# Graph layer with experts and layer norm: rows of x in the order of partitions, expert weights laid out by partition

### What does this kernel compute?

```python
scores = x.mean(axis=1) @ router_w + router_b
top1 = jnp.argmax(scores, axis=-1)
support = jnp.einsum('bnh,bhk->bnk', x, expert_w[top1])
out = jnp.einsum('bnm,bmk->bnk', adj, support)
# mean and var of out per feature over all batches of one expert (segment sums)
y = (out - m) * inv * bn_gamma[top1] + bn_beta[top1]
return layernorm(x + relu(y), axis=-1)          # over the 512 features of a row
```

### What was edited?

The x tiles of the row stage are loaded, and the results stored, with rows 4p to 4p + 3 on partition p, 8 KB per partition in one piece, where four rows 128 apart, of 2 KB each, were four pieces. For this the output rows must leave the turn in that order: the host permutes the columns of the transposed adjacency, so that column c * 128 + p belongs to node 4p + c. The last three batches are still stored chunk by chunk, now with a stride of 8 KB between the 2 KB pieces in DRAM. The host also lays the weights out so that the four pieces of a partition follow each other, and their load is 8 KB per partition. Nothing on the compute engines is changed.

```diff
-    w_v = w.rearrange("e (c p) k -> e p c k", p=P)
-    x_rows = x.rearrange("b (c p) h -> b p c h", p=P)
-    out_rows = out.rearrange("b (c p) h -> b p c h", p=P)
+    out_by4 = out.rearrange("b (p c) h -> b p (c h)", c=C)
...
             def load_rows(j, q):
-                sp.dma_start(slot(X0 + j).rearrange("p (c h) -> p c h", c=C),
-                             x_rows[bass.ds(j, 1)].rearrange("b p c h -> (b p) c h")).then_inc(loaded_row[q], 16)
+                sp.dma_start(slot(X0 + j), x_by4[bass.ds(j, 1)].rearrange("b p f -> (b p) f")).then_inc(loaded_row[q], 16)
 
             def store_rows(j):
...
-                sp.dma_start(out_rows[bass.ds(j, 1)].rearrange("b p c h -> (b p) c h"),
-                             slot(X0 + j).rearrange("p (c h) -> p c h", c=C)).then_inc(stored, 16)
+                sp.dma_start(out_by4[bass.ds(j, 1)].rearrange("b p f -> (b p) f"), slot(X0 + j)).then_inc(stored, 16)
...
-                    sp.dma_start(out_rows[j, :, c, :], slot(X0 + j, c)).then_inc(stored, 16)
+                    sp.dma_start(out_by4[j, :, c * H:(c + 1) * H], slot(X0 + j, c)).then_inc(stored, 16)
...
-                pool.dma_start(slot(w_stage_last if last else w_stage).rearrange("p (c k) -> p c k", c=C),
-                               w_v[bass.ds(e, 1)].rearrange("e p c k -> (e p) c k")).then_inc(loaded_w_last if last else loaded_w, 16)
+                pool.dma_start(slot(w_stage_last if last else w_stage),
+                               w[bass.ds(e, 1)].rearrange("e p f -> (e p) f")).then_inc(loaded_w_last if last else loaded_w, 16)
...
-        "adj_t": np.ascontiguousarray(np.swapaxes(adj, 1, 2)),
-        "w": np.ascontiguousarray(L0_gnn_expert_w),
+        "adj_t": np.ascontiguousarray(np.transpose(np.reshape(adj, (len(adj), 128, -1, H)), (0, 3, 2, 1))).reshape(np.shape(adj)),
+        "w": np.ascontiguousarray(np.transpose(np.reshape(L0_gnn_expert_w, (E, H // 128, 128, H)), (0, 2, 1, 3))).reshape(E, 128, -1),
```

### What does the profiler show before the change?

How to read it: one execution, slowest core, us unless ns; L and a number is a source line. 1 busy time by engine, 2 the same in 40 slices (tenths; PEclk the granted TensorE clock), 3 DMA queues, 4 the chain that set the end, 5 groups by cost and what they waited for, 6 DMA issues and landing times.

```text
span 451.3 us, 7016 instructions
## 1 busy us (share of the span) xinstructions
PE 402.1 (89%) x1890; PEld 334.5 (74%) x1890; DVE 359.1 (80%) x821; ACT 241.5 (54%) x488; POOL 139.2 (31%) x166
## 2 busy tenths in 40 slices
PE   7879999999999999999999999999999995575620
PEld 6658888888888888888888888888888885464520
DVE  4887977786968787878778787878784689999992
ACT  4534363645454545454545454545452527999992
POOL 3453404040404040404040403031200008999940
PEclk9989999999999999999999999999999999969785
DMA  7743625343433435252525252525202778899998
GB/s 225 241 163 124 273 97 184 105 175 116 163 137 142 155 123 179 100 186 93 186 93 186 93 186 93 186 93 186 93 6 93 282 259 292 283 389 408 408 407 339
DMA packets 28315, 85.07 MB, mean 189 GB/s; under 512 B 2064, under 2 KB 2064, under 8 KB 24592
## 3 DMA queue, kind: packets, MB, share of 16 engines
q1 hardware_dynamic: 23952, 68.18, 42.0%
q0 software_dynamic: 4352, 16.78, 10.7%
HBM read 68.18 MB, written 16.78 MB: 188 GB/s over the span
## 4 chain that ended last, share of the span: by engine, by line
PE 77%; DVE 10%; issue 4%; POOL 3%; DMA 2%; ACT 1%; DVEq 1%; POOLq 0%; SPq 0%
PE bank L743 25%; PE bank L745 25%; PE bank L744 25%; DVE arena L699 4%; POOL arena L317 3%; DVE arena L712 2%; DVE xlo L497 1%; PE bank L853 1%; DMA arena<-x_dram 1%; DVE alo L497 1%; DMA arena<-adj_t_dram 1%; PE bank L750 0%; DVE arena L642 0%; ACT router_w_rows L468 0%; DVEq L699 0%
## 5 line engine op out<-in xcount | busy, mean ns | idle before, releaser
L743 PE MATMUL bank<-ahi,xhi 128*128 128x512 f32 x256 | 102.4, 400 | 5.5 <-DVE alo L497 3.3
L745 PE MATMUL bank<-ahi,xlo 128*128 128x512 f32 x256 | 100.6, 393 | 0.0
L744 PE MATMUL bank<-alo,xhi 128*128 128x512 f32 x256 | 100.3, 392 | 0.0
L743 PE MATMUL bank<-thi,whi 128*128 128x512 f32 x240 | 93.4, 389 | 0.0
L745 PE MATMUL bank<-thi,wlo 128*128 128x512 f32 x240 | 93.4, 389 | 0.0
L744 PE MATMUL bank<-tlo,whi 128*128 128x512 f32 x240 | 93.4, 389 | 0.0
L267 POOL DMA_DIRECT2D arena<-w_dram x16 | 12.4, 776 | 245.1 <-issue 245.1
L384 ACT ACTIVATE thi<-bank 128x512 fp32r<-128x512 f32 x64 | 38.0, 597 | 76.0 <-PE bank L745 75.4
L374 ACT ACTIVATE whi<-arena 128x512 fp32r<-128x512 f32 x60 | 32.9, 620 | 68.6 <-DMA arena<-w_dram 68.6
L529 DVE TENSOR_TENSOR tlo<-bank,thi 128x512 fp32r<-128x512 f32 x64 | 43.8, 687 | 32.0 <-ACT thi L384 32.0
L497 DVE TENSOR_TENSOR xlo<-arena,xhi 128x512 fp32r<-128x512 f32 x64 | 43.8, 740 | 24.3 <-ACT xhi L352 19.3
(11 more groups left out here) (90 smaller groups left out, 539.3 us busy)
## 6 DMA issues: line engine op xcount, KB each, us to landing
arena<-x_dram SPq DMA_DIRECT2D x30, 1024.0 KB, 5.5
arena<-w_dram POOLq DMA_DIRECT2D x16, 1024.0 KB, 5.8
arena<-adj_t_dram SPq DMA_DIRECT2D x14, 1024.0 KB, 4.8
out_dram<-arena SPq DMA_DIRECT2D x13, 1024.0 KB, 11.1
out_dram<-arena SPq DMA_DIRECT2D x12, 256.0 KB, 4.9
arena<-x_dram SPq DMA_DIRECT2D x8, 256.0 KB, 5.5
arena<-adj_t_dram SPq DMA_DIRECT2D x8, 256.0 KB, 5.7
router_w_rows<-router_wt_dram SPq DMA_DIRECT2D x1, 1024.0 KB, 7.2
```

The costliest lines, as they stand in the source:

```text
L743: nc.tensor.matmul(dst, shi, mhi, start=start, stop=False)
L744: nc.tensor.matmul(dst, shi, mlo, start=False, stop=False)
L745: return nc.tensor.matmul(dst, slo, mhi, start=False, stop=stop)
```

### How long did it take before?

| what | value |
|---|---|
| median of 3 runs | 453.48 us (453.33 to 453.81) |
| profiled execution, its own time | 453.12 us |
| its span | 451.3 us |
| TensorE busy | 402.1 us (89%) |
| VectorE busy | 359.1 us (80%) |
| ScalarE busy | 241.5 us (54%) |
| GpSimd busy | 139.2 us (31%) |
| DMA, mean over the span | 85.07 MB in 28315 packets, 189 GB/s |

### What did the forecast say?

The prediction took the backlog of transfers, ending after VectorE's chain, as the bound. Gains of about 1.1, 0.3 and about 0.4 us summed to 1.8 us, giving 451.7 us, range 449.7 to 453.8 us.

### What happened to the run time?

New time over old: 0.9952, so close to no change.

| what | before | after |
|---|---|---|
| median, the two kernels timed together | 453.40 us (452.94 to 453.81, 6 runs) | 451.02 us (450.37 to 451.75, 6 runs) |
| ratio to before, 95% interval | | 0.9952 [0.9942, 0.9962] |
| profiled execution, its own time | 453.12 us | 451.50 us |
| its span | 451.3 us | 449.7 us |
| DMA packets for 85.07 MB | 28315 | 15131 |

The account below looks back on a forecast made before the run.

Parts of the forecast that it names:

- What bounds the end: End of the row stage: VectorE's chain and the transfers run side by side, and the backlog of transfers ends last.
- The weights count 0 us: Main loop: expert weights arrive in larger pieces, but TensorE is always busy and never waits for a weight load; 0 us.
- About 1.1 us: 388 to 400 us: engines full at only 283 and 371 GB/s, about 1.5 us of transfer; about 1.1 us comes back.
- no change: Rival: low rates come from mixed reads and writes, not piece size; time within 0.2%, chance 0.31.
- 0.3 us: The 40 us after 400 us: 410 GB/s against 407 gives 0.3 us.
- About 0.4 us: Last twelve stores, still 2 KB pieces, each issue 1040 ns behind a full queue; a shorter backlog gives about 0.4 us.
- The sum: 1.8 us: Whole kernel: the gains of about 1.1, 0.3 and about 0.4 us together make 1.8 us.
- At most 2.6 us: Kernel end: VectorE's end near 444 us plus 3.5 us landing gives 447.5 against 450.1 us, capping the gain.
- The way to a slower time: Row stage: larger loads delay queued stores and VectorE's rows by about 1.5 us, ending at 455.0 us; slower, chance 0.09.

### Why the time fell, and where the prediction was right and wrong

The main cause: in the last 50 us the DMA engines have more to move than they can, and behind VectorE's last instruction a backlog of stores is left to drain. In the kernel after, an x load and a store of 1 MB each are issued about every 4.2 us from 398.6 to 415.6 us, which would take 495 GB/s. With loads and stores in 8 KB pieces the engines move 426 GB/s instead of 407, so that the backlog is shorter. From VectorE's end to the end of the span it was 7.4 us and is 5.3 us. With the stores of two batches left out, and so without backlog, the kernels with 2 KB and with 8 KB pieces took 449.57 and 449.59 us: the change is then worth nothing, within about 0.6 us for each.

**What bounds the end: right.** The prediction read two chains side by side, VectorE's and the transfers', and a backlog of transfers that ends last. Two stores less (2 MB) made the kernel before 3.6 us faster (3.1 to 4.2), with VectorE's end unmoved at 443.85 us against 443.93.

**The weights count 0 us: right as far as it was tested.** With only the weights' layout put back to 2 KB pieces the ratio to the kernel before was 0.9954 [0.9936, 0.9972], against 0.9952 of the whole change. From 40 to 350 us TensorE is busy for all of 310 us before and after. The loads of the weights land in 5.1 us instead of 5.8. ScalarE, which makes the high parts of the weights, waited 57.6 us for them in all instead of 68.6, but TensorE did not wait. With the stores of two batches left out, the change with its new layout of the weights brought nothing.

**"About 1.1 us" from the low rate before 400 us: wrong.** The prediction took the 283 and 371 GB/s seen from 388 to 400 us as a cost of 2 KB pieces. But the rates barely moved: 347 to 362 GB/s from 386 to 396 us and 370 to 375 from 396 to 400, which is (15 x 10 + 5 x 4) KB, 0.4 us at 407 GB/s. Even that is not clear of the scatter: from 386 to 396 us the six kernels with larger pieces in the row stage moved 337 to 371 GB/s, the two with 2 KB pieces alone 338 and 347. The low rate of that stretch has another cause, which these runs don't settle. The clause on "no change" that the prediction held against itself, that the low rates come from reads and writes mixed and not from the size of a piece, was wrong about the time; about this stretch, the part on the size of a piece was nearly right, and mixed reads and writes were not tried.

**"0.3 us" from the full stretch: wrong, and the largest miss.** The prediction took 410 GB/s, from slices of 1 us of the main loop in which an 8 KB load of x was under way, as what 8 KB pieces reach, against 407. Measured: 426 against 407 from 400 to 430 us and 422 against 407 from 430 to 440, which is (19 x 30 + 15 x 10) KB = 720 KB, 1.8 us. The slices had hinted at it: their 410 GB/s came at a DMA share of 0.97, and the 407 at 1.05. Rate over share is 423 against 388 GB/s. That puts 8 KB pieces ahead, though it makes too much of it: it is 9%, where the rate rose by 4.7%. Another slice of the main loop with 8 KB pieces, from 201 to 202 us, had moved 426 GB/s at 1.02. Where the engines can be filled, the share belongs to the comparison.

**"About 0.4 us" from the issue of the last stores: it is not a term of its own.** The median issue did fall, from 1040 to 396 ns, and the last one moved from 446.6 to 444.4 us, right behind VectorE. But it fell to 420 ns too in the kernel with 2 KB pieces and two stores less. A long issue goes with a queue full of pieces, and the time it seems to cost is the backlog's, already counted. It is no measure of the backlog: in the kernel after, an x load at 411 us is issued in 0.33 us, where it took 2.61 before, and the DMA engines are just as full, at 1.01 of their share.

**The sum: 1.8 us forecast, 2.2 us measured (1.7 to 2.6), from other terms.** In the two traces 0.4 + 1.8 = 2.2 us of transfer were saved up to 440 us. From 440 to 445 us the kernel after moved 379 GB/s where the kernel before moved 406, which gives back 27 x 5 KB, 0.3 us. The spans differ by 1.6 us, so some 0.3 us are not accounted for. One term was too large and one too small, and a third was no term: that the total came close is in part luck.

**"At most 2.6 us": too low for a kernel without backlog.** The prediction let the last store land 3.5 us after VectorE's end, the quickest landing of a chunk store, as if no store could do better, and took 450.1 us for the end before, where the span ended at 451.3. The 3.5 us was the quickest of that trace, behind a full queue. Without the backlog they landed in 2.1 to 3.7 us, median 3.0, and the kernel before gained 3.6 us. The change itself stayed under the bound.

**The way to a slower time, by 1.5 us on VectorE, because larger loads delay the stores and the rows behind them: not seen.** VectorE's end moved by 0.5 us, and no wait of VectorE for a load is in the trace of the row stage, before or after.

The Trainium skill, "DMA: Bandwidth & Descriptors", section "Why small descriptors are slow (HBM only)", states a fixed overhead of about 3 cycles per packet beside one cycle per 32 bytes, and its section "Where 436 GB/s comes from" a ceiling of 435 GB/s from 16 ports at 850 MHz. An estimate by that page, with each piece taken as one packet, is 435 x 64 / 67 = 416 GB/s for 2 KB, 425 for 4 KB and 430 for 8 KB. The traces agree in direction and order, with 407, 418 and 426 GB/s, and show more for the overhead: 4.8 ns a piece, worked out from 407 and 426, where 3 cycles at 850 MHz would be 3.5 ns.

### What carries over to other kernels?

Where a profile shows the compute engines done and the DMA engines still full, the end is bytes over rate: fewer bytes help, and so does a higher rate: here 4.7% more rate over some 40 us gave 2.2 us, and 2 MB less gave 3.6 us. Compare two shapes of transfer with the DMA share beside the rate, from stretches that are full, and take the direction from it and not the size (9% by rate over share here, 4.7% measured). Don't lay the low rate of another stretch to the size of a piece. Once the backlog was gone the size of the pieces was worth nothing here, so check first that it is there at the end.

### What did the runs show that was not expected?

- Pieces of 2 KB are not yet at the top rate: 407 GB/s with 2 KB, 418 with 4 KB and 426 with 8 KB, each over 30 us with loads and stores mixed. In time per piece on each of 16 engines (piece x 16 / rate), 80.5, 156.8 and 307.7 ns, which is 4.8 ns plus 37.9 ns for each KB, within 1 ns. An estimate without the 4.8 ns is 433 GB/s.
- Two pieces of 4 KB per partition already bring more than half of the rise in rate, so one single run per partition is not what counts. Whether it matters how far apart 2 KB pieces lie in DRAM is not settled. The chunk stores of the kernel before, whose pieces follow each other, ran at 406 GB/s from 440 to 445 us; pieces 8 KB apart ran at 379 in the kernel after, and at 402 in the kernel with 8 KB pieces in the full stores alone.
- VectorE's chain ended at 443.85 to 443.94 us in the three profiles where the x loads had 2 KB pieces, and at 444.15 to 445.40 us in the five with larger ones. No wait in the traces names the loads; the cause is open, one profile of each is little, and it was not tried further.
- The weight loads, which GpSimd issues, are counted as 256 packets of 4 KB each before, though a piece was 2 KB, and as 128 of 8 KB after; the mean issue fell from 776 to 575 ns.
